# A recommendation model's kernel: the last pair of blocks in another order, 64 rows of each direct tile by ScalarE, and one more tile fetched by SyncE in slices of 10 rows

## What was changed

The direct tile of each pair is split 64 to 64 rows between SP and ScalarE (72 to 56 before). The tile before the last one is fetched row by row as well, all by SP, 10 rows a turn after its share of the direct tile, so SP's loop over turns is written out. In the last tile SP has 80 rows and ScalarE 48, in three lots of 16. GpSimd issues 399 gathers. On TensorE, VectorE and ScalarE the last pair has another order, and the last pair's first top layer sums in `bottom_bank` in place of `top1_bank`. ScalarE's program for the first block of the last pair is unchanged but for the number of rows in each lot.

```diff
+SLICE = 10
-SP_ROWS, SP_LOADS = 72, (24, 24, 24)
-ACT_LOADS = (28, 28)
-END_SP_ROWS, EARLY_LOADS, END_SP_LOADS = 92, (24,), (24, 24, 20)
-END_ACT_LOADS = (12, 12, 12)
+SP_ROWS, SP_LOADS = 64, (32, 32)
+ACT_LOADS = (32, 32)
+END_SP_ROWS, EARLY_LOADS, END_SP_LOADS = 80, (24,), (28, 28)
+END_ACT_LOADS = (16, 16, 16)
...
-    t_last = [(0, 4), (4, 6), (6, 8), (8, 10), (GATHERS - 1, GATHERS), (10, 11), (11, 12)]
+    t_last = [(0, 4), (4, 7), (GATHERS - 2, GATHERS), (7, 9), (9, 10), (10, 11)]
     p_last = [(0, 8), (8, 12), (12, 16)]
-    V_PIECES = (8, 12, 8)
+    V_PIECES = (12, 12, 8)
...                                                     SP
+            def slice_rows(r0, count):
+                with ExitStack() as held:
+                    regs = [held.enter_context(sp.register(f"slice{r0 + k}")) for k in range(count)]
+                    sp.load(regs, direct_at[:, TURNS, r0:r0 + count])
+                    for k in range(count):
+                        at = sp.snap(regs[k], donate=True, min_val=0, max_val=(FIELDS * VOCAB - 1) * ROW_BYTES)
+                        sp.dma_start(sliced[r0 + k:r0 + k + 1, :].bitcast(U8),
+                                     table_bytes[bass.ds(at, ROW_BYTES)].rearrange("(a n) -> a n", a=1)
+                                     ).then_inc(s_sliced, 16)
...
-            with sp.Fori(1, PAIRS // 2 - 1) as u:
-                direct_rows(2 * u, 1, "sp_loop", True)
-                direct_rows(2 * u + 1, 0, "sp_loop", True)
-            direct_rows(TURNS - 2, 1, "sp_last", True)
+            for turn in range(2, TURNS - 1):
+                direct_rows(turn, (turn + 1) % 2, f"sp{turn}", True)
+                slice_rows(SLICE * (turn - 2), min(SLICE, P - SLICE * (turn - 2)))
             direct_rows(TURNS - 1, 2, "sp_end", False, END_SP_LOADS, sum(EARLY_LOADS))
...                                                     GpSimd
-                fetched = (DIRECT, LAST) if i == PAIRS - 1 else (DIRECT,)
+                fetched = (DIRECT, LAST - 1, LAST) if i == PAIRS - 1 else (DIRECT,)
...                                                     ScalarE, every pair
-                    fetch(half, at[0:6])
+                    fetch(half, at[0:8])
                     vectors(2 * i, 0, 1)
-                    fetch(half, at[6:17])
+                    fetch(half, at[8:20])
                     vectors(2 * i, 0, 2)
-                    fetch(half, at[17:28])
+                    fetch(half, at[20:32])
...                                                     ScalarE, last pair
                 vectors(2 * i + 1, 1, 2, t_last)
-                probability(i - 1)
                 last_kept(0)
                 vectors(2 * i + 1, 1, 3, t_last)
                 vectors(2 * i + 1, 1, 4, t_last)
+                last_kept(1)
                 vectors(2 * i + 1, 1, 5, t_last)
-                last_kept(1)
-                vectors(2 * i + 1, 1, 6, t_last)
+                probability(i - 1)
                 last_kept(2)
...                                                     VectorE
+            def last_pair(i):
+                dve.wait_ge(s_prod, NP * (2 * i))
+                bottom_relu(i)
+                products_kept(0, 2 * i - 1, 1, 1)
+                products_kept(1, 2 * i, 0, 0)
+                products_kept(1, 2 * i, 0, 1, range(QUADS - 1))
+                relu1(i - 1)
+                last_kept(0)
+                relu2(i - 1)
+                last_kept(1)
+                last_kept(2)
+                relu1(i, bottom_bank)
+                relu2(i)
...                                                     TensorE
+            def last_pair(i):
+                pe.wait_ge(s_prob, i - 1)
+                layer1_dense(i - 1, False)
+                bottom_layer(i)
+                products(2 * i - 1, 1, 1, False)
+                transposes(2 * i, 0, 0, i, False)
+                transposes(2 * i, 0, 1, i, False)
+                products(2 * i, 0, 0, False)
+                transposes(2 * i, 0, 2, i, False)
+                transposes(2 * i, 0, 3, i, False)
+                products(2 * i, 0, 1, False)
+                last_transposes(0)
+                layer1(i - 1, 0)
+                last_products(0, 0, 0, 4)
+                last_transposes(1)
+                last_products(1, 0, 4, 8, end=True)
+                last_transposes(2)
+                layer2(i - 1, False)
+                last_transposes(3)
+                last_products(2, 2, 14, 16)
+                last_products(3, 1, 8, 11)
+                last_transposes(4)
+                last_products(4, 1, 11, 12, end=True)
+                last_layer1_dense(i)
+                layer3(i - 1)
+                last_transposes(5)
+                last_products(5, 2, 12, 14, end=True)
+                last_layer1(i)
+                layer2(i, False)
+                layer3(i)
```

More of the change, by code:

```diff
@@ L78, in dlrm_kernel @@
     ACT_ROWS = P - SP_ROWS
-    assert sum(SP_LOADS) == SP_ROWS and sum(ACT_LOADS) == ACT_ROWS and PAIRS % 2 == 0
+    assert sum(SP_LOADS) == SP_ROWS and sum(ACT_LOADS) == ACT_ROWS and SLICE * (TURNS - 3) >= P and PAIRS % 2 == 0
     assert sum(EARLY_LOADS) + sum(END_SP_LOADS) == END_SP_ROWS and sum(END_ACT_LOADS) == P - END_SP_ROWS
@@ L96, in dlrm_kernel @@
         tw1_pair = sb("tw1_pair", [P, RUN, TOP1])
-        index_sb = sb("index_sb", [P, (1 + BLOCKS) * GATHERS + 2 * TURNS], I32)
+        index_sb = sb("index_sb", [P, (1 + BLOCKS) * GATHERS + 2 * (TURNS + 1)], I32)
         xT_sb = first_sb[:, 0:SAMPLES]
@@ L116, in dlrm_kernel @@
         rows = sb("rows", [P, BLOCKS * GATHERS], U32)
[L117 to L121, removed]
+        direct_wrap = sb("direct_wrap", [P, TURNS + 1])
+        direct_clip = sb("direct_clip", [P, TURNS + 1])
+        direct_row = sb("direct_row", [P, TURNS + 1])
+        direct_byte = sb("direct_byte", [P, TURNS + 1], I32)
+        direct_at = sb("direct_at", [1, TURNS + 1, P], I32)
         direct = sb("direct", [P, 3, EMB])
+        sliced = sb("sliced", [P, EMB])
         gathered = sb("gathered", [P, 2, GATHERS, EMB])
@@ L162, in dlrm_kernel @@
         s_gather = [[sem(f"s_gather{p}_{k}") for k in range(GATHERS)] for p in range(2)]
+        s_sliced = sem("s_sliced")
         s_trans = sem("s_trans")
@@ L180, in dlrm_kernel @@
         table_bytes = emb.rearrange("f v d -> (f v d)").bitcast(U8)
-        IDX = GATHERS + 2 * TURNS
+        IDX = GATHERS + 2 * (TURNS + 1)
         HEAD = IDX + 2 * GATHERS
@@ L242, in _ @@
             with nc.allow_non_contiguous_dma("columns of 128 addresses become rows"):
-                for t in range(TURNS // 2, TURNS):
+                for t in range(TURNS // 2, TURNS + 1):
                     sp.dma_start(direct_at[:, t, :], direct_byte[:, t:t + 1]).then_inc(s_direct_more, 16)
             sp.wait_ge(s_direct_at, 16 * (TURNS // 2 - 1))
-            sp.wait_ge(s_direct_more, 16 * (TURNS // 2))
-            direct_rows(1, 0, "sp_second")
+            sp.wait_ge(s_direct_more, 16 * (TURNS // 2 + 1))
+            def slice_rows(r0, count):
[7 more added lines that the diff above has]
+                                     ).then_inc(s_sliced, 16)
+            direct_rows(1, 0, "sp1")
             direct_rows(TURNS - 1, 2, "sp_early", False, EARLY_LOADS)
-            with sp.Fori(1, PAIRS // 2 - 1) as u:
-                direct_rows(2 * u, 1, "sp_loop", True)
-                direct_rows(2 * u + 1, 0, "sp_loop", True)
-            direct_rows(TURNS - 2, 1, "sp_last", True)
+            for turn in range(2, TURNS - 1):
+                direct_rows(turn, (turn + 1) % 2, f"sp{turn}", True)
+                slice_rows(SLICE * (turn - 2), min(SLICE, P - SLICE * (turn - 2)))
             direct_rows(TURNS - 1, 2, "sp_end", False, END_SP_LOADS, sum(EARLY_LOADS))
@@ L364, in pair @@
                     vectors(2 * i + 1, 1, 0)
-                    fetch(half, at[0:10])
+                    fetch(half, at[0:11])
                     vectors(2 * i + 1, 1, 1)
-                    fetch(half, at[10:19])
+                    fetch(half, at[11:22])
                     vectors(2 * i + 1, 1, 2)
-                    fetch(half, at[19:28])
+                    fetch(half, at[22:32])
                     if not first:
@@ L404, in _ @@
             act.wait_ge(s_direct_at, 16 * (TURNS // 2 - 1))
-            act.wait_ge(s_direct_more, 16 * (TURNS // 2))
+            act.wait_ge(s_direct_more, 16 * (TURNS // 2 + 1))
             with act.Fori(0, PAIRS // 2 - 1) as u:
@@ L426, in direct_addresses @@
             def direct_addresses():
-                idx = index_sb[:, GATHERS + TURNS:IDX]
+                idx = index_sb[:, GATHERS + TURNS + 1:IDX]
                 nc.vector.tensor_scalar(direct_wrap[:], idx, 0.0, float(VOCAB), ALU.is_lt,
@@ L435, in direct_addresses @@
                 nc.vector.scalar_tensor_tensor(out=direct_row[:], in0=direct_clip[:], scalar=0.0,
-                                               in1=index_sb[:, GATHERS:GATHERS + TURNS], op0=ALU.max,
```

(49 more changed lines are left out.)

## What the kernel has to compute

```python
h = relu(dense_x @ bw1 + bb1)              # 13 -> 256
x_bottom = relu(h @ bw2 + bb2)             # 256 -> 128
sparse_embs = emb_tables[field_idx, sparse_x]
combined = concatenate([x_bottom[:, None, :], sparse_embs], axis=1)      # 27 vectors of 128
interactions = einsum('bfd,bgd->bfg', combined, combined)
rows, cols = triu_indices(27, k=1)
x_final = concatenate([x_bottom, interactions[:, rows, cols]], axis=-1)
t = relu(x_final @ tw1 + tb1)              # -> 128
t = relu(t @ tw2 + tb2)                    # -> 64
return sigmoid(t @ tw3 + tb3)
```

## The kernel as it stood

| what | before |
|---|---|
| median of three runs | 521.78 us (521.75 to 522.07) |
| the profiled execution, its own time | 523.24 us |
| its span | 521.2 us |
| mean granted TensorE clock | 0.726 of full |
| TensorE matmul busy | 371.3 us (71%), 1888 instructions |
| VectorE busy | 280.3 us (54%) |
| ScalarE busy | 90.7 us (17%) |
| GpSimd busy | 379.0 us (73%) |
| rows issued by SP for direct tiles | 1172 |
| rows issued by ScalarE for direct tiles | 876 |

### Profiler output for the unedited kernel

How to read it: one execution, slowest core, us unless ns; L and a number is a source line. 1 busy time by engine, 2 the same in 40 slices (tenths; PEclk the granted TensorE clock), 3 DMA queues, 4 the chain that set the end, 5 groups by cost and what they waited for, 6 DMA issues and landing times.

```text
span 521.2 us, 10707 instructions
## 1 busy us (share of the span) xinstructions
PE 371.3 (71%) x1888; PEld 306.6 (59%) x1888; DVE 280.3 (54%) x1122; ACT 90.7 (17%) x372; POOL 379.0 (73%) x406
## 2 busy tenths in 40 slices
PE   3556877767776687877767876767767767886775
PEld 1444766555664566756546764756656556774764
DVE  5156544556544466545466455466644466454563
ACT  1111121211211111121111111111111211211142
POOL 6777777777777777777777777777777777777750
PEclk9977767787777776766777577685876777575685
DMA  4222222222222222222222222222222222222210
GB/s 115 55 53 58 54 57 56 54 60 53 58 53 56 56 53 59 52 58 55 54 57 53 59 53 55 56 53 60 53 56 55 53 59 52 60 53 56 57 42 1
DMA packets 19859, 28.85 MB, mean 55 GB/s; under 512 B 10959, under 2 KB 13264, under 8 KB 19793
## 3 DMA queue, kind: packets, MB, share of 16 engines
q0 software_dynamic: 12800, 26.24, 19.4%
q1 hardware_dynamic: 4246, 1.67, 1.4%
q10 hardware_dynamic: 2760, 0.46, 0.5%
HBM read 28.31 MB, written 0.01 MB: 54 GB/s over the span
## 4 chain that ended last, share of the span: by engine, by line
POOL 49%; issue 19%; PE 17%; DMA 9%; ACTq 2%; DVE 1%; ACT 1%; POOLq 0%
POOL gathered L275 49%; PE p_wide L566 10%; DMA gathered<-in_emb,rows 9%; PE top_bank L625 4%; PE t_bank L551 2%; ACTq L326 2%; PE top_bank L638 1%; PE p_wide L605 1%; DVE dots L470 1%; ACT dots L310 1%; ACT vecs L295 1%; DVE dots L477 0%; ACTq L323 0%; DVE dots L499 0%; DVE top L463 0%
## 5 line engine op out<-in xcount | busy, mean ns | idle before, releaser
L275 POOL DMA_INDIRECT gathered<-in_emb,rows x400 | 378.3, 946 | 124.0 <-issue 116.4
L470 DVE COPY dots<-p_wide 26x56 f32<-26x56 f32 x988 | 241.7, 245 | 218.7 <-PE p_wide L566 203.4
L551 PE MATMUL t_bank<-ident,gathered 128*128 128x128 f32 x389 | 112.6, 356 | 134.1 <-DMA gathered<-in_emb,rows 133.3
L566 PE MATMUL p_wide<-vecs 128*128 128x104 f32 x992 | 190.0, 370 | 1.0 <-ACT vecs L295 0.3
L566 PEld LDWEIGHTS p_wide<-vecs 128*128 128x128 f32 x992 | 178.6, 278 | 12.7 <-issue 10.8
L551 PEld LDWEIGHTS t_bank<-ident,gathered 128*128 128x128 f32 x389 | 60.6, 169 | 176.7 <-DMA gathered<-in_emb,rows 161.2
L295 ACT COPY vecs<-t_bank 128x494 f32<-128x494 f32 (+5 forms) x329 | 78.0, 300 | 378.6 <-PE t_bank L551 289.1
L625 PE MATMUL top_bank<-dots,tw_pair 128*128 128x128 f32 x224 | 39.6, 349 | 1.9 <-DVE dots L477 1.9
L625 PEld LDWEIGHTS top_bank<-dots,tw_pair 128*128 128x128 f32 x224 | 38.9, 268 | 2.1 <-DVE dots L477 2.1
L524 PE MATMUL bottom_bank<-first_sb 13*128 (+1 forms) x64 | 11.8, 306 | 4.2 <-DMA first_sb<-in_first 4.2
L524 PEld LDWEIGHTS bottom_bank<-first_sb 13*128 13x128 f32 x64 | 8.7, 193 | 6.7 <-DMA first_sb<-in_first 4.2
(11 more groups left out here) (33 smaller groups left out, 48.2 us busy)
## 6 DMA issues: line engine op xcount, KB each, us to landing
direct<-in_emb SPq DMA_DIRECT2D x1172, 0.5 KB
direct<-in_emb ACTq DMA_DIRECT2D x876, 0.5 KB
gathered<-in_emb,rows POOLq DMA_INDIRECT x400, 2.9
tw_pair<-in_pair_weights SPq DMA_DIRECT2D x1, 448.0 KB, 4.4
square_sb<-in_square SPq DMA_DIRECT2D x1, 227.5 KB, 3.0
index_sb<-in_index SPq DMA_DIRECT2D x1, 195.0 KB, 3.1
direct_at<-direct_byte SPq DMA_DIRECT2D x9, 0.5 KB, 3.5
first_sb<-in_first SPq DMA_DIRECT2D x1, 117.0 KB
```

The source lines that it names most:

```text
L275: nc.gpsimd.indirect_dma_start(gathered[:, par, k, :], None, table, bass.IndirectOffsetOnAxis(rows[:, b * GATHERS + k:b * GATHERS + k + 1] ...
L470: last = nc.vector.tensor_copy(to, at)
L551: last = nc.tensor.transpose(t_bank[c % 2][:, (k - k0) * P:(k - k0 + 1) * P], at, ident[:])
L566: last = nc.tensor.matmul(p_wide[m][:, cols:cols + QUADS * FIELDS], four.rearrange("p j f -> p (j f)"), four[:, :, 1:VECS], start=True, st ...
```

## Measured

Change in run time: +1.9%.

| what | after |
|---|---|
| median of four runs | 532.21 us (530.78 to 532.83) |
| ratio to before (521.91 us beside it) | 1.0191, 95% interval 1.0172 to 1.0210 |
| the profiled execution, its own time, and its span | 531.97 us, 529.9 us |
| mean granted TensorE clock | 0.746 of full |
| GpSimd busy, gathers | 377.4 us, 399 |

The kernel is 1.9% slower, by 10.3 us of median time and by 8.7 us between the two profiled spans.

A forecast was written before the change was run, and what follows sets the result against it. The prediction took ScalarE's row chain in the last pair, not gathers, as the bound: 4.2 us later first copy and 3.8 us longer lots put the fourth copy near 505; 505 + 25 = 530 us span, likeliest time 529.0 us, range 523.0 to 533.0.

The forecast's parts named there:

- One gather less gains nothing: GpSimd's last gather ends 1.25 us sooner than 503.8 us, not counting because the last pair no longer waits for gathers.
- Four more rows in each of three lots cost 3.8 us: ScalarE, last pair's first block: four extra rows per lot between copies add 3 x 1.27 = 3.8 us.
- Before, the fourth copy sat ready for over 4 us: Last pair before the change: transposes were done, yet ScalarE's fourth chunk copy sat ready for over 4 us.
- The later first copy, 4.2 us: Last pair: small layers and products come first, so ScalarE's first copy starts near 486.3 us, not 482.07, delaying the row chain.
- From the fourth copy to the end 24 to 25 us: Last pair's tail: took 24.1 us before; the new order should save a little without gather waits, but 24 to 25 us taken.
- The last stretch: From the last copies of dots at 511.87 us to the end: 9.3 us, forecast to stay.
- Nothing changes in the loop: Loop over pairs: ScalarE's 8 more rows a pair, 2.5 us, fall in time it spends waiting.
- Span 530 us, time 529.0 us: Whole kernel: 505 + 25 = 530 us of span, 8 to 9 us over 521.2; likeliest time 529.0 us.
- the 505 us forecast: Last pair's first block: ScalarE's fourth copy starts near 505 us, 8 us late, when nearly all gathers have landed.

## Looking back

### Why the prediction was right on the cause, and 3 us short on the time

The main cause of the loss is ScalarE's chain in the first block of the last pair, where it issues rows of the last tile one by one between its copies: after the change the chain starts later and its lots are longer. With its lots back at 12 rows the kernel took 528.54 us in place of 532.21 us, and with the first transposes ahead of the products again as well 526.82 us, about 6 of the 10 us by the ratios. With that tile gathered by GpSimd, so that neither ScalarE nor SP issues rows for it, and all the rest of the new order kept, it took 521.07 us; this takes away 48 rows of ScalarE, of which the kernel before had 36 too, and shows how much hangs on the chain, not how much of it is new. The remaining 4 us (a ratio of 1.0077 with both put back) show in the trace as 3.4 us of span, 2.0 us of them in a later first copy, but were not traced to one part of the change.

**One gather less gains nothing: right.** The last gather was issued 2.0 us sooner (500.81 against 502.84 us; 1.25 us was forecast), and TensorE waited 8.38 us for ScalarE's fourth copy then. No part of it reached the end.

**Four more rows in each of three lots cost 3.8 us: right, a little small.** From the first copy to the fourth it took 19.71 us against 15.01, 4.70 us more. The rows account for 15.50 - 11.49 = 4.0 us (5.19 + 5.02 + 5.29 us against 3.82 + 3.88 + 3.79). The rest is that the addresses are loaded ahead of each lot: from the start of a copy to the first row it took 1.34 us in place of 1.10 in the first lot, and some 0.2 us more in the others. With the lots at 12 rows alone the kernel was 0.78% better, which is 4.1 us. The Trainium skill (DMA: Bandwidth & Descriptors, Issuing engines are not separate DMA queues) says that issuing from several engines saves only the sequencer's time, which is usually small beside the DMA. Here that time, 0.32 us a row and 5.2 us a lot, was the one that counted, since the sequencer that spends it also holds the next copy back.

**Before, the fourth copy sat ready for over 4 us: wrong, without harm to the sum.** The second and third lot of before and its fourth chunk's one transpose:

```profile
488.19 3.88 ACTq L326 DMA_DIRECT2D direct<-in_emb  x12
...
493.25 3.79 ACTq L326 DMA_DIRECT2D direct<-in_emb  x12
...
496.40 0.27 PE L551 MATMUL t_bank<-ident,gathered 128*128 128x128 f32 x1
```

That transpose ended at 496.67 us, 0.4 us ahead of the copy at 497.08. The 4.25 us that the profile gives as idle ahead of this copy are the time since ScalarE's copy before, and for 3.79 us of it ScalarE was issuing. So before the change the row chain led by less than half a microsecond there. It still came last, at 497.04 us, so there was no wait that longer lots could have filled.

**The later first copy, 4.2 us: the direction right, the size and part of the reason wrong.** It came 3.0 us later, at 485.09 us. The prediction priced the products that now run first at the 3.58 us of before. They took 1.93 us. The row of granted clock for that stretch, before and then after (columns: stretch and its length, busy time and count of TensorE, its weight loads, VectorE, ScalarE and GpSimd, granted clock, DMA share, GB/s), says why:

```profile
481.77:485.35 3.58, 3.58 (x19) 3.58 (x19) 2.12 (x9) 0.65 (x2) 2.67 (x4) 0.51 0.25 61
```

```profile
482.63:484.56 1.93, 1.93 (x20) 1.93 (x19) 1.82 (x9) 0.00 (x0) 1.34 (x2) 1.00 0.22 47
```

Before, the products ran at the lower level of TensorE's clock (0.51, 1.2 GHz), after a wait of 0.79 us for a gather; after, they followed 5 us of work without a break, from 477.65 us on, and had the upper one (1.00, 2.4 GHz). The wait alone does not decide it: with the first transposes ahead of the products again and the lots at 16 rows, the products came after a wait of 1.12 us and took 1.94 us at the upper level. Against the shorter products, the transpose ahead of them started 1.5 us later than before, which the prediction didn't foresee:

```profile
479.65 1.06 PE L551 MATMUL t_bank<-ident,gathered 128*128 128x128 f32 x4
```

This is the row of before; after, that transpose, the last of the block before, ran at 481.19 us. Putting the first transposes back ahead of the products moved the first copy by 2.3 us with lots of 16 rows and by 2.0 us with lots of 12. With them back the first copy was still 0.7 us behind the kernel before in the one (482.81 us) and 2.0 us in the other (484.08 us). So the order is worth 2.0 to 2.3 us. The rest may come from gathers that land later, which no run shows: without the slices they landed sooner, and the first copy moved by less than 1 us. The later first copy costs only through the rows behind it, as it came at 486.71 us in the kernel without row issues.

**From the fourth copy to the end 24 to 25 us: right, 25.10 us, but partly by luck.** It stayed at 25.0 to 25.4 us in the three kernels that moved only the fourth copy (to 501.74 us with lots of 12 rows, 502.92 with the first transposes ahead, 499.65 with both). It is 1.0 us more than before, and one step of it accounts for more than that, which the prediction does not have: the products behind the fourth copy took 3.74 us after the change and 2.03 us before. The row of before, and the one of granted clock after the change:

```profile
497.46 2.03 PE L566 MATMUL p_wide<-vecs 128*128 128x104 f32 x16 [0.35 <-ACT vecs L295]
```

```profile
505.18:508.92 3.74, 3.74 (x17) 3.74 (x18) 0.00 (x0) 0.00 (x0) 0.00 (x0) 0.50 0.00 0
```

TensorE had stood idle for 8.38 us ahead of them. In the run without row issues it waited 0.42 us and the same 16 products took 2.03 us at a granted clock of 1.00. The Trainium skill (TensorE: Matmul & The Clock Gate, Part 1: The HAM clock gate) says that an idle array is gated to 1.2 GHz. By that rule the products behind the wait of 8.38 us start at the lower level, and the trace agrees, with 0.50 granted. So the row chain costs a second time, 1.7 us, by leaving TensorE with nothing to do; all the rest from the fourth copy on is 0.7 us shorter than before, of which the 14 products of the last pair's first top layer, 2.95 us against 3.33, make up 0.4. The last stretch, from the last copies of dots on, was forecast to stay at 9.3 us and took 8.9 us.

**Nothing changes in the loop: right for the pace, wrong for the gathers.** GpSimd's 944 ns a gather and its cadence are those of before, but the median time to landing rose from 2.9 to 4.9 us, and TensorE's last work ahead of the pair came 1.5 us later, as said. With the slices out the landing was 4.0 us, with or without SP's turns written out. The time hardly followed: 525.71 and 526.37 us against 526.82 us with the slices in.

**Span 530 us, time 529.0 us: the span right by terms that offset each other, the last step wrong.** The span was 529.9 us. Its first copy came 1.2 us less late than forecast and its lots cost 0.9 us more, so that the fourth copy stood at 504.80 us, near the 505 us forecast; that the sum hit within 0.1 us is luck. The time was 532.21 us. The profiled executions take about 2.05 us more than their spans (523.24 beside 521.2, 531.97 beside 529.9 us). The prediction went from 530 us of span to 529.0 us of time without a working, down by 1.0 where the rows say up by 2.0, which would have given 532 us. The difference of the medians, 10.3 us, is 1.6 us more than that of the spans, because the profiled run of before was 1.3 us above its median and that of after 0.2 us below; what made the one of before slow was not traced.

Left open: how the 1 us of extra landing time that is left without the slices comes about. The split of rows was not undone alone. The Trainium skill (DMA: Bandwidth & Descriptors, Why a DMA increments its semaphore by 16 and not by 1) says that the size of a copy's slowest dimension above 1 sets how many of the 16 DMA engines it runs on: a tile of 128 partitions takes all 16, and a contiguous copy of one dimension is spread only if software splits it. If the single rows are not split, each runs on one engine that the gathers also need. The queue that carries ScalarE's rows agrees as far as it goes: it took 3024 packets with 1008 rows and 2760 with 876, two more for each row more, where a gather of 128 rows took 32. No run here shows which engine a packet took.

### What to carry to other kernels

A DMA issued from an engine that also computes costs that engine its issue time, and where the engine's copy is what others wait for, this is on the path even though a profile counts the engine 17% busy: read the ACTq rows beside the ACT rows, and look whether each copy starts as a lot of issues ends. Rows that fit in the waits of a loop may have no such room in the last round, so the last round's issues are better placed on an engine that has nothing else to do, or ahead of it; here a gather more on GpSimd in place of the last tile's rows took 521.07 us against 532.21. When a forecast goes from a trace to a measured time, take the profiled run's own time for the offset, not the median.

### What the runs showed of the hardware

Gathers landed later beside more single-row transfers. With 138 rows of 512 bytes a pair (about 31 us) in place of 128, 64 of them by ScalarE in place of 56, the median from issue to landing was 4.9 us (4.5 to 5.5 in five such kernels) in place of 2.9 us. With 128 rows, 64 of them by ScalarE, it was 4.0 us in two kernels. The DMA engines' mean busy share was only 0.26 of the 16, against 0.22 before. A row's issue took ScalarE 0.32 us, and in the last pair's first block each of its next three copies waited until a whole lot was issued. Sixteen products of 128 x 104 took 1.93 to 2.03 us or 3.58 to 3.75 us, by the clock that was granted (1.00 or 0.50), both in the same kernel and within 25 us of each other.
